# Attention outputs multiplied by their reciprocals on VectorE instead of GpSimd, and group statistics one head earlier

### What is the reference?

```python
h = _group_norm(x, gn_w, gn_b)                       # 32 groups, statistics over 16 channels x 1024
qkv = jnp.einsum('oc,bcn->bon', qkv_w, h.reshape(B, C, N)) + qkv_b[None, :, None]
q, k, v = ...                                        # each (8, 8 heads, 64, 1024)
attn = jnp.einsum('bhdi,bhdj->bhij', q, k) * HEAD_DIM ** (-0.5)
attn = jax.nn.softmax(attn, axis=-1)
out = jnp.einsum('bhij,bhdj->bhdi', attn, v)
out = jnp.einsum('oc,bcn->bon', proj_w, out.reshape(B, C, N)) + proj_b[None, :, None]
x = x + out.reshape(B, C, H, W)
# the second layer chooses 256 positions of each input, attends among them and projects again
```

### What does the change do?

The product o_normed = num_den * o_normed leaves GpSimd's program and stands in VectorE's, at a fixed step of each pair of heads (16 steps): the even head's at step 1, 1, 1 or 0, and the odd head's at step 7, 9, 8 or 8, by the pair's place in the input. o_high on ScalarE follows at the odd head's step, and o_low on VectorE moves from step 8 to step 8, 11, 10 or 10. The statistics of the next input move from steps 1, 3, 4 and 5 of head 3 to steps 2, 4 and 6 of head 2 and step 1 of head 3. GpSimd keeps the power function of the group scale alone. In the second layer's program of VectorE the last product stands behind the first guard (which makes the importances finite).

```diff
+NORM_EVEN, NORM_ODD, LOW_O = (1, 1, 1, 0), (7, 9, 8, 8), (8, 11, 10, 10)
+
+def pair_step(h, s):
+    return h // 2, (h % 2) * STEPS + s
@@ scalar, step
-            if h % 2 == 0 and h > 0 and s == 7:
-                o_high(h // 2 - 1)
+            g, at = pair_step(h, s)
+            if g > 0 and at == NORM_ODD[g % PAIRS]:
+                o_high(g - 1)
@@ vector
+        def normalise(h):
+            a = h % 2
+            rows = slice(a * HD, (a + 1) * HD)
+            dve.wait_ge(s_rb[a], 16 * (h // 2 + 1))
+            dve.wait_ge(s_nd, 2 * h + 2)
+            tt(on[rows, :], nd[rows, a, :], on[rows, :], ALU.mult).then_inc(s_on, 1)
@@ vector, step
-                if h % HEADS == 3 and s in (1, 3, 4, 5):
-                    tile_stats(b, (1, 3, 4, 5).index(s))
+                if h % HEADS == 2 and s in (2, 4, 6):
+                    tile_stats(b, s // 2 - 1)
+                if h % HEADS == 3 and s == 1:
+                    tile_stats(b, CT - 1)
                 if h % HEADS == 5 and 3 <= s < 7:
                     normed_low(b, s - 3)
-            if h % 2 == 1 and h > 1 and s == 0:
-                o_low(h // 2 - 1)
+            g, at = pair_step(h, s)
+            if g > 0 and at == NORM_EVEN[g % PAIRS]:
+                normalise(2 * g - 2)
+            if g > 0 and at == NORM_ODD[g % PAIRS]:
+                normalise(2 * g - 1)
+            if g > 0 and at == LOW_O[g % PAIRS]:
+                o_low(g - 1)
             if block:
                 reduce_max(*block, (h, s))
...
         p_low(TILES - 1)
+        normalise(ALL_HEADS - 2)
         reciprocal(ALL_HEADS - 1)
-        then(dve, lambda: o_low(ALL_PAIRS - 1), last_residual)
+        then(dve, lambda: normalise(ALL_HEADS - 1), lambda: o_low(ALL_PAIRS - 1), last_residual)
@@ gpsimd
-        def normalise(h):
-            a = h % 2
-            rows = slice(a * HD, (a + 1) * HD)
-            pool.wait_ge(s_rb[a], 16 * (h // 2 + 1))
-            pool.wait_ge(s_nd, 2 * h + 2)
-            if a == 1:
-                pool.wait_ge(s_rstd, min((h + 5) // HEADS + 1, BATCH))
-            nc.gpsimd.tensor_tensor(on[rows, :], nd[rows, a, :], on[rows, :], ALU.mult).then_inc(s_on, 1)
-
         def rstd(b):
             pool.wait_ge(s_gst, gst((b, "var")))
-            if b > 0:
-                pool.wait_ge(s_on, HEADS * (b - 1) + 3)
...
         rstd(0)
-        for h in range(1, ALL_HEADS):
-            b = h // HEADS + 1
-            if h % HEADS == 4 and b < BATCH:
-                rstd(b)
-            normalise(h - 1)
-        normalise(ALL_HEADS - 1)
+        for b in range(1, BATCH):
+            rstd(b)
         then(pool)
@@ second_vector
             product_low(0)
             guard(0)
+            last_normalise()
             product_low(1)
             last_o_low()
```

More of the change, by code:

```diff
@@ L1561, in second_scalar, with second_vector @@
                             rows_high(0)
-        def second_vector(dve, last_o_low, last_residual):
+        def second_vector(dve, last_normalise, last_o_low, last_residual):
             v = nc.vector
```

### What does the profiler show before the change?

One profiled execution on the slowest core, in us unless ns is written; L12 is line 12 of the kernel. 1 busy time (PEld: TensorE's weight loads), 2 busy tenths in 40 slices (PEclk: granted clock), 3 DMA queues, 4 the chain that ended last, 5 costly groups with the idle time before them and its releaser, 6 DMA issues.

```text
span 2692.6 us, 33331 instructions
## 1 busy us (share of the span) xinstructions
PE 2602.0 (97%) x11856; PEld 2182.9 (81%) x11856; DVE 2069.5 (77%) x2654; ACT 1573.5 (58%) x1930; POOL 237.5 (9%) x134
## 2 busy tenths in 40 slices
PE   6999999999999999999999999999999987799998
PEld 5788888888888888888888888888888876688887
DVE  6788768876887688768876887688767867878863
ACT  4667646764676467646764676467646763333321
POOL 1010100010101000101010000000000111110010
PEclk9999999999999999999999999999999998899999
DMA  4522132213221322232223222322222344566444
GB/s 162 174 61 84 53 111 67 83 55 110 67 83 56 110 67 79 60 106 69 81 59 105 64 88 59 102 63 87 63 75 60 113 149 180 188 220 234 172 157 172
DMA packets 154849, 279.49 MB, mean 104 GB/s; under 512 B 51776, under 2 KB 52032, under 8 KB 154176
## 3 DMA queue, kind: packets, MB, share of 16 engines
q1 hardware_dynamic: 152128, 268.98, 31.3%
q0 software_dynamic: 2560, 8.39, 0.9%
HBM read 180.04 MB, written 63.18 MB: 90 GB/s over the span
## 4 chain that ended last, share of the span: by engine, by line
PE 83%; DVE 6%; issue 4%; DMA 3%; ACT 3%; SPq 1%; POOL 0%; POOLq 0%; DVEq 0%; ACTq 0%
PE tiles L500 8%; PE tiles L496 8%; PE tiles L448 8%; PE tiles L409 8%; PE tiles L410 8%; PE tiles L411 8%; PE tiles L523 8%; PE tiles L516 8%; PE tiles L517 8%; PE tiles L1348 5%; PE tiles L1398 2%; DVE row_max_top L728 1%; PE tiles L422 1%; DVE p_low L735 1%; PE tiles L1431 1%
## 5 line engine op out<-in xcount | busy, mean ns | idle before, releaser
L589 ACT ACTIVATE p_high<-tiles 128x1024 fp32r<-128x1024 f32 x512 | 525.5, 1026 | 576.9 <-PE tiles L500 575.7
L728 DVE TENSOR_REDUCE row_max_top<-tiles 128x1 fp32r<-128x1024 f32 x507 | 619.3, 1221 | 301.5 <-PE tiles L448 295.8
L735 DVE TENSOR_TENSOR p_low<-p_full,p_high 128x1024 fp32r<-128x1024 f32 x512 | 661.7, 1293 | 96.9 <-ACT p_full L593 92.0
L593 ACT ACTIVATE p_full<-tiles 128x1024 f32<-128x1024 f32 x512 | 522.4, 1020 | 0.0
L516 PE MATMUL tiles<-p_high,v_high 128*128 128x512 f32 x1024 | 406.3, 397 | 2.5 <-ACT p_high L589 2.1
L517 PE MATMUL tiles<-p_high,v_low 128*128 128x512 f32 x1024 | 400.4, 391 | 0.0
L905 POOL TENSOR_TENSOR o_normed<-num_den,o_normed 64x1024 f32<-64x1024 f32 x64 | 169.1, 2643 | 1854.7 <-DMA o_normed<-rec_rows 1854.7
L448 PE MATMUL tiles<-k_high_low,q_high_high 128*128 128x512 f32 x1024 | 325.7, 400 | 2.8 <-DVE row_max_top L718 1.1
L500 PE MATMUL tiles<-q_low_max,k_high_one 65*128 65x512 f32 x1024 | 323.2, 397 | 1.9 <-DMA q_low_max<-row_max_top 1.4
L496 PE MATMUL tiles<-q_high_high,k_high_low 128*128 128x512 f32 x1024 | 317.7, 391 | 7.5 <-DVE row_max_top L728 7.2
L523 PE MATMUL tiles<-p_low,v_high 128*128 128x512 f32 x1024 | 317.9, 392 | 3.6 <-DVE p_low L735 3.6
(11 more groups left out here) (164 smaller groups left out, 3112.0 us busy)
## 6 DMA issues: line engine op xcount, KB each, us to landing
x_tiles<-in_x SPq DMA_DIRECT2D x64, 512.0 KB, 5.8
w_high<-w_split SPq DMA_DIRECT2D x126, 256.0 KB, 2.7
w_low<-w_split SPq DMA_DIRECT2D x126, 256.0 KB, 2.9
k_high_one<-k_high_low SPq DMA_DIRECT2D x128, 128.0 KB, 2.3
q_high_high<-q_high_high SPq DMA_DIRECT2D x128, 128.0 KB, 2.3
o_normed<-rec_rows SPq DMA_DIRECT2D x64, 256.0 KB, 3.6
x<-x_tiles SPq DMA_DIRECT2D x32, 512.0 KB, 5.1
x_full<-x SPq DMA_DIRECT2D x32, 512.0 KB, 7.3
```

What stands on the lines that cost most here:

```text
L589: nc.scalar.activation(ph[:, r, :], ring[:, r, :], ACT.Exp, scale=ATT_SCALE).then_inc(s_ph, 1)
L593: nc.scalar.activation(p_full[:, r, :], ring[:, r, :], ACT.Exp, scale=ATT_SCALE).then_inc(s_p32, 1)
L728: nc.vector.reduce_max(mtop[:, h % 2, i:i + 1], max_place(*at), AX_X).then_inc(s_mx, 1)
L735: tt(pl[:, r, :], p_full[:, r, :], ph[:, r, :].bitcast(F32), ALU.subtract).then_inc(s_pl, 1)
```

### How long did it take before?

| | before |
|---|---|
| median of 3 runs | 2690.69 us |
| the profiled execution, its own time | 2694.43 us |
| its span | 2692.6 us |
| busy in the span: TensorE, VectorE, ScalarE, GpSimd | 97%, 77%, 58%, 9% |
| TensorE busy from 100 to 2120 us | 2008.2 of 2020 us |
| VectorE busy from 886 to 1148 us | 204.14 of 262 us |
| o_normed<-num_den,o_normed on GpSimd, 64x1024 | 64 times, mean 2643 ns, 169.1 us in all |
| p_low, 128x1024 on VectorE | 512 times, mean 1293 ns |
| last such product on GpSimd starts | 2193.21 us |

### What was expected?

TensorE, with work for nearly every microsecond of the first layer, was taken as the bound, so only its waits could be gained. 2690.7 - 8 (waits) - 3 (layer's end) + 2 (second layer) gave about 2682 us, range 2675 to 2690 us.

### Did it help?

Change in run time: -0.18%.

The changed kernel takes 2688.55 us (median of 21 runs, 2684.55 to 2689.89), the kernel before 2692.45 us (21 runs, 2689.46 to 2700.99). The ratio is 0.9982, with a 95% interval of 0.9975 to 0.9988: 0.18% faster, about 4.8 us, and clear of the noise. The profiled execution took 2688.90 us, with a span of 2687.1 us.

What follows compares the result with a forecast made beforehand.

Steps and rivals of the forecast that it cites:

- the ended collision: First layer: beside GpSimd's product VectorE's h_low took 2.58 us instead of 1.21 us, the row maximum came late, TensorE waited 0.78 us.
- the old waits: First layer: TensorE waits 7.2 and 1.7 us behind row maxima, 2.1 us behind an exponential; of 11 us, 7 to 9 go.
- I expect few new waits: First layer: 64 products, some 75 us, join VectorE, busy for 78%, in steps where it waited 1.4 to 2 us.
- the fullest step: Step with one statistics tile and one product: about 2.7 us more on VectorE, about covered by TensorE's projection and weighing matmuls.
- The 3 us at the layer's end: First layer's end: two p_low took 4.42 us beside a product; TensorE's 1.97 us wait and slower matmuls, 3 us gained.
- The 0 to 3 us lost in the second layer: Second layer: the last product, behind VectorE's first finite-value guard, holds a weight load on the queue, costing 0 to 3 us.

### Why the prediction had the direction and twice the size

The change moved 64 products of 64x1024 numbers from GpSimd to VectorE. The prediction was 2682 us from 2690.7 us, 8.7 us less, with a range of 2675 to 2690 us; 2688.55 us were measured, 0.18% or 4.8 us less by the ratio. The time lies in the range; the gain is about half of the forecast. The outcome with the highest chance, faster by over 0.2% (0.64), did not come: 0.18% lies within 0.2%, which had 0.26. By the traces, 10 to 12 us of ended waits stand against some 8 us of new delays, and the last input adds 2 to 6 us of gain.

**The main cause, the ended collision, was right.** The kernel got faster because GpSimd's products no longer hold up VectorE's subtractions. While GpSimd multiplied two SBUF tensors, a subtraction of VectorE that reads two SBUF tensors stood still: h_low took 2.58 us instead of 1.22 us, p_low 1293 ns on average instead of 1222 ns. The late subtraction delayed the row maximum behind it, and the next scores waited for that. With a product of unused numbers added on GpSimd, whose result no computation reads, p_low was at 1288 ns again and the kernel took 2702.37 us, 0.39% more than before. With all other parts of the change in place but the product left on GpSimd it took 2696.22 us, 0.20% more than before, against 0.18% less with the product on VectorE. So the engine of the product is worth about 0.38%, 10 us; the two ratios come from two sets of runs, each beside the kernel before.

The Trainium skill, "SBUF — State Buffer", section "Who interferes with whom", states that a VectorE instruction with two SBUF inputs contends with a GpSimd instruction that reads SBUF, that the order of issue decides which of two contending instructions blocks, and that a VectorE instruction with at most one SBUF input, outside the 2-port modes, does not contend. The traces agree with it: h_low began at 1315.79 us, the product ended at 1317.27 us, and h_low ended 1.10 us after that; where a p_low had begun 0.02 us ahead of the product, it kept its 1.23 us and the product took 3.46 us; the row maxima, which read PSUM, took 1221 ns before and 1222 ns after.

**The size of the old waits was about right, a little low.** The prediction let 7 to 9 of 11 us go. Step lengths show it best, a step's length being the time from its first matmul of p_high by v_high to the next step's. The wait of 0.78 us behind the late row maximum in step 6 of head 5 made the step 1.02 us longer, in each of seven inputs, 7 us. The border of heads 2 and 3 gave 0.66 us per input by the first trace of the kernel before and 0.46 us by the second, 3 to 4 us in six inputs.

**The step that failed is "I expect few new waits".** It rested on the reading that the added work stands in steps where VectorE waited 1.4 to 2 us for the next maximum. Of the eight steps of an input that get a product, the trace before shows an idle time of 2.00, 1.26 and 1.17 us ahead of the maximum in step 1 of head 2, step 7 of head 0 and step 1 of head 4, and at most 0.03 us in the other five; two of those, step 0 of heads 5 and 7, give up an o_low as they get the product. So in step 0 of head 6, before and after:

```profile
1324.69 1.51 DVE L748 SCALAR_TENSOR_TENSOR k_high_low<-tiles,bias_qk,k_high_low 64x512 fp32r<-64x512 f32 x2
1326.23 1.23 DVE L728 TENSOR_REDUCE row_max_top<-tiles 128x1 fp32r<-128x1024 f32 x1
```

```profile
1328.92 1.51 DVE L756 SCALAR_TENSOR_TENSOR k_high_low<-tiles,bias_qk,k_high_low 64x512 fp32r<-64x512 f32 x2
1330.46 1.22 DVE L842 TENSOR_TENSOR o_normed<-num_den,o_normed 64x1024 f32<-64x1024 f32 x1
1331.71 1.23 DVE L736 TENSOR_REDUCE row_max_top<-tiles 128x1 fp32r<-128x1024 f32 x1
```

The sentence also looked at VectorE only, and in the fullest step it let TensorE's work cover 2.7 us of additions "about". The steps show four new delays in each of seven inputs. In step 1 of head 3, where one statistics tile and one product stand ahead of the row maximum, 0.31 us. In step 1 of head 6, right behind the product of step 0, 0.19 us. Both are absent where the product stayed on GpSimd. In steps 0 and 1 of head 5, 0.36 us, and of head 7, 0.33 us; these last two are ScalarE's, and they are there too where the product stayed on GpSimd. The change takes o_high one step later there, from step 7 of the pair to step 8, behind the 1.39 us of q_high and ahead of the copy to num_den that TensorE's next accumulation needs. Together that is 1.2 us per input, some 8 us in seven inputs, set against some 10 to 12 us of ended waits. The prediction had not priced the move of o_high at all. With those two o_high put behind that copy in the changed kernel, and nothing else altered, it took 2681.78 us, 0.40% less than before instead of 0.18%, and both of ScalarE's delays were gone.

**The 3 us at the layer's end were read from one execution.** There two p_low took 4.42 us beside the last product but one, TensorE waited 1.97 us and its granted clock was 0.66 on average in the 5 us behind the wait. In a second trace of the same kernel the wait was 0.76 us, the granted clock stayed at 1.00, and the last head took 21.5 us instead of 23.8 us; after the change it takes 21.6 us. So the 3 us are not shown as a lasting gain of the last head. The whole last input took 255.0 and 251.4 us before the change and 249.4 us after, so 2 to 5.6 us went there.

**The 0 to 3 us lost in the second layer are neither shown nor excluded.** From the last step of the first layer to the end it took 509.2 and 505.0 us in the two traces before and 506.7 us after; the scatter of one kernel is larger than the term.

**What stays open.** The statistics' move out of head 3 is worth 0.16% by the ratios, with intervals that only just part (0.9989 to 1.0007 with them back in head 3, 0.9975 to 0.9988 as changed). The step lengths put it in step 3 of head 3, which a statistics tile then shares with the moved o_low and which is 0.50 us longer. A change of the product alone, with o_high and o_low in their old steps, was not tried. The first two heads took 54.7 to 60.1 us in seven traces, and 55.8 to 60.1 us in three of them whose program is the same there; what makes that scatter is open. It is as large as the whole gain, so the gain rests on the ratio of many runs and not on one trace beside another.

### What carries over to other kernels?

When work leaves an engine that another one collides with, count two sums: what the collisions cost the bottleneck (here 1.0 us in one step and about 0.6 us at one border of each input, out of eight products), and what every engine that changes its order now does ahead of the next thing the bottleneck waits for. The second sum has to be made for each engine whose instructions change place, not only for the one that gets the new work: a copy that frees an accumulator goes ahead of a copy that nothing waits for. Of the new delays, 0.1 to 0.3 us in a step, only ScalarE's 0.3 us in head 7 stands in the list of waits; lengths of equal steps, compared across two traces, show them all. Most of these lengths agree to 0.02 us from input to input, a few scatter by 0.2 us and more, so each is taken over several inputs.

### What did the runs show of the hardware?

- The same collision has two forms. If GpSimd is first, its product keeps its 2.38 to 2.40 us and the subtraction that begins beside it is held, p_low up to 3.41 us instead of 1.22 us. If a subtraction is running, it keeps its 1.23 us and the product is longer, 3.46 us where it began 0.02 us behind. The product of 2.66 us beside the slow h_low had both, a p_low that had begun 0.83 us ahead of it and h_low behind it. Where a row maximum, which reads PSUM, was running at its start, a product of the kernel before took 2.39 to 2.40 us. Which one occurs can change from one execution to the next.
- A product of 32 partitions on GpSimd took as long as one of 64, both of 1024 columns: 2.38 us at the shortest, and 2.59 us against 2.64 us on average, with what the collisions added. The same product of 64x1024 took 1.22 us on VectorE, as long as a subtraction of 128x1024.
- After the wait of 1.97 us in the first trace before, TensorE's granted clock was 0.66 on average from 2180 to 2185 us, between its two levels of 1.2 and 2.4 GHz, and matmuls took 0.63 us instead of 0.39 us. In the 5 us behind waits of 0.76 us (before, second trace) and 0.99 us (after) it stayed at 1.00.
